# Two-tile maxima banks, a later inverse, and the first chunks' output work inside the last attention item

### Which function is being tuned?

```python
std_attn = softmax(where(mask, -inf, q @ k.T * scale));  std_out = std_attn @ v
geo_attn = softmax(where(mask, -inf, read_lines @ J_write.T * inc_scale));  geo_out = geo_attn @ geo_v
combined = (1 - gate) * std_out + gate * geo_out
x = layernorm(x + combined @ out_w + out_b)
x = layernorm(x + (silu(x @ wg.T) * (x @ wu.T)) @ wd.T)
```

### Which lines change?

- Tiles of maxima that together are at most 512 wide share one bank per head of the pair, and both are computed ahead of the standard score product; 34 slots hold one use of the banks each.
- The maxima are split into their two bf16 parts before the transpose, and one row DMA carries both parts.
- The inverse of the first batch's denominators is at step 18 of the ninth item, not 10.
- In the last item chunk 0 is weighed and mixed at steps 7 and 8, its output product runs in steps 13, 14 and 16 into the maxima's banks, and VectorE takes the sums and moments. Chunk 1 is loaded in the item before, weighed by GpSimd in the last item and mixed by VectorE; chunk 2 is loaded in the last item. The second buffers are laid into an operand set that is no longer used.
- The wait for the last stores of the attention outputs is at the start of the next stage's DMA queue, no longer at the end of `attend`.

```diff
-DEN_STEP = 10
+DEN_STEP = 18
+WEIGH_STEP = 7
+PRODUCT_AT = ((13, 0), (13, 1), (14, 0), (16, 0))
...
-    early = [f for qt in (1, 2) for f in fulls(qt)] + [cuts(qt, 3) for qt in (0, 1, 2)] + [cuts(2, 1)]
-    late = fulls(3)
-    both = {13: cuts(0, 0, 2), 16: cuts(1, 0, 2), 24: cuts(2, 0, 2), 27: cuts(0, 1) + cuts(1, 1),
-            32: cuts(3, 0, 2), 5: cuts(3, 1, 3)}
+    early = [cuts((qt, 0), (qt, 2)) for qt in (0, 1)] + [cuts((0, 1), (1, 1))] + fulls(1) + [cuts((1, 3))] + fulls(2)
+    early += [cuts((0, 3)), cuts((2, 3)), cuts((2, 1), (3, 1)), cuts((2, 0), (2, 2))]
+    late = [cuts((3, 3))] + fulls(3) + [cuts((3, 0), (3, 2))]
...
+        spare = sets[1]
         late = {
-            "att": [sb("att0", [P, 2, NK, CH])], "rr": [sb("rr0", [P, 2, NK, CH])],
+            "att": [sb("att0", [P, 2, NK, CH]),
+                    spare["v"][:, :, :].rearrange("p (k n j) w -> p k n (j w)", k=2, n=NK)],
...
# SyncE, item 14 (chunk 1), the last item (chunk 2), the end of attend
+                    q.wait_ge(pv_done, it * NPV)
+                    load_att(q, raw, rden, 1, 1, late)
+                    load_x(q, x, 1, 1, late)
...
+                if it == ITEMS - 1:
+                    q.wait_ge(late["mix_ready"], 1)
+                    load_att(q, raw, rden, 2, 0, late)
...
             store(ITEMS - 1, NQT - 1)
-            for i in range(2):
-                q.wait_ge(on_st[i], ITEMS * NQT // 2 * 16)
...
# SyncE, rows
-                    for i in range(2):
-                        ...
-                            q.dma_start(dst.rearrange("p (k t) -> p k t", t=P),
-                                        mrow[part][at:at + n, i, :]).then_inc(m_in[part], 16)
+                        at = (2 * kind + a) * 2 * n
+                        q.dma_start(dst.rearrange("p (k t) -> p k t", t=P),
+                                    mrow[part][at:at + 2 * n, :])\
+                         .then_inc(m_in[part], 16)
...
# GpSimd, in the last item
+                        if it == ITEMS - 1:
+                            residual(g, 0, 0, weights["out_b"], late)
+                            weigh(g, 1, 1, late, g_passed)
+                            residual(g, 1, 1, weights["out_b"], late)
...
# TensorE
+            def max_tiles_of(it, to, h):
...
+                at, last = 0, [None, None]
+                for u in MAX_IN[h]:
+                    qb, k0, w, _ = MAXT[u]
+                    for a in range(2):
+                        i = RING.place[h, a]
+                        if not at:
+                            bank_free(it, i)
+                        rows = slice(HALF * a, HALF * a + DOT_MAIN)
+                        last[a] = pe.matmul(mx[:, RING.bank[i], at:at + w], q_set[rows, 0, qb * P:(qb + 1) * P],
+                                            k_set[rows, 0, k0:k0 + w], start=True, stop=True)
+                        if u == MAX_IN[h][-1]:
+                            last[a].then_inc(mx_ready, 1)
+                    at += w
...
+def first_product(pe, tt, to, mix, wo, late):
+    for k in range(NK):
+        last = pe.matmul(to, mix[:, k, tt * P:(tt + 1) * P], wo[:, k, :], start=k == 0, stop=k == NK - 1)
+    last.then_inc(late["prod_ready"], 1)
...
# VectorE, turn
+                def highest(kind, maxima, rounded, done):
+                    v.tensor_reduce(out=top[part][:, kind, :, :], in_=mp[kind][:, :, blocks, :], axis=AX.X, op=ALU.max,
+                                    negate=True).then_inc(maxima, 1)
+                    v.wait_ge(maxima, nit + 1)
+                    v.tensor_copy(high[part][:, kind, :, :], top[part][:, kind, :, :]).then_inc(rounded, 1)
+                    v.wait_ge(rounded, nit + 1)
+                    v.tensor_copy(columns[:, kind, :, 0, :], high[part][:, kind, :, :])
+                    v.tensor_tensor(out=columns[:, kind, :, 1, :], in0=top[part][:, kind, :, :],
+                                    in1=high[part][:, kind, :, :], op=ALU.subtract).then_inc(done, 1)
...
-                v.tensor_copy(mrow[part][:, 0, :], src).then_inc(mrow_high[part], 1)
-                v.wait_ge(mrow_high[part], nit + 1)
-                v.tensor_tensor(out=mrow[part][:, 1, :], in0=src, in1=mrow[part][:, 0, :], op=ALU.subtract)\
-                 .then_inc(mrow_ready[part], 1)
+                v.tensor_copy(mrow[part][:, :], mx[0:8 * n, RING.bank[i], 0:P]).then_inc(mrow_ready[part], 1)
...
# VectorE, last item (the weighing was at s == 3)
+                        for tt in range(TT):
+                            if s == PRODUCT_AT[tt][0] + 1:
+                                first_sum(v, 0, 0, tt, mx[:, tt % MX_RING, 0:D], late)
+                        if s == PRODUCT_AT[-1][0] + 1:
+                            v.wait_ge(late["sums_ready"], TT)
+                            moments(v, 0, 0, late["sums"], late, v_passed)
+                            v.wait_ge(late["part_ready"], 1)
+                            mixed(v, 1, late)
...
# finish, TensorE
-            out_chunk(0, 0, True, False)
+            out_chunk(1, 1, False, True)
             turn_normed(0, 0, True)
             round_(0, 0, True, True)
...
# finish, VectorE
-            add_up(0, 0, FIRST, True)
             scales(1, 0, 1)
             normalise(0, 0, FIRST, True)
-            blend(1, 1, True)
             round_(0, 0, True, True, False, True)
```

More of the change, by code:

```diff
@@ L146, in max_places @@
         at = at[:next(n for n, h in enumerate(at) if (TURN[part] - h) % NPV == 1) + 1]
[L147 to L151, removed]
+        assert len(at) == len(mine)
+        for h, us in zip(at, mine):
+            out[h] = us
+            assert sum(MAXT[u][2] for u in us) <= CH
+    assert sorted(u for us in out for u in us) == list(range(NMT))
     return out
@@ L156 @@
 LEAD = TURN[LATE] + 1
+NTILE = 2 * sum(1 for us in MAX_IN if us)
 class Ring:
@@ L164, in __init__ @@
         for h in range(NPV):
-            for u in MAX_IN[h]:
+            if MAX_IN[h]:
                 for a in range(2):
-                    self.add((u, a), at % MX_RING, tiles, None)
+                    self.add((h, a), at % MX_RING, tiles, None)
                     at, tiles = at + 1, tiles + 1
@@ L333, in mixed, with weigh, first_sum, moments @@
                     in1=late["att"][par][:, DOT, :, :], op=ALU.add).then_inc(late["mix_ready"], 1)
+def weigh(g, c, par, late, passed):
+    g.wait_ge(late["att_in"][par], (c // 2 + 1) * 8 * 16)
+    g.sem_inc(passed, 1)
+    g.tensor_tensor(out=late["att"][par][:, :, :, :], in0=late["att"][par][:, :, :, :],
+                    in1=late["rr"][par][:, :, :, :], op=ALU.mult).then_inc(late["part_ready"], 1)
+def first_product(pe, tt, to, mix, wo, late):
+    for k in range(NK):
+        last = pe.matmul(to, mix[:, k, tt * P:(tt + 1) * P], wo[:, k, :], start=k == 0, stop=k == NK - 1)
+    last.then_inc(late["prod_ready"], 1)
+def first_sum(v, c, par, tt, source, late):
+    v.wait_ge(late["prod_ready"], c * TT + tt + 1)
+    if tt == 0:
+        v.wait_ge(late["xb_ready"], c + 1)
+    v.tensor_tensor(out=late["sums"][:, tt, :], in0=source, in1=late["x"][par][:, tt, :],
+                    op=ALU.add).then_inc(late["sums_ready"], 1)
+def moments(v, c, norm, sums, late, passed):
+    stat, mean_var, var_eps = late["stat"], late["mean_var"], late["var_eps"]
+    for tt in range(TT):
+        v.bn_stats(stat[:, norm, tt, :], sums[:, tt, :]).then_inc(late["stat_ready"][norm], 1)
+    v.wait_ge(late["stat_ready"][norm], (c + 1) * TT)
+    v.sem_inc(passed, 1)
+    for tt in range(TT):
+        last = v.bn_aggr(mean_var[:, norm, tt, :], stat[:, norm, tt, :])
+    last.then_inc(late["mv_ready"][norm], 1)
+    v.wait_ge(late["mv_ready"][norm], c + 1)
+    v.tensor_scalar(var_eps[:, norm, :], mean_var[:, norm, :, 1], EPS, None, ALU.add)\
+     .then_inc(late["var_ready"][norm], 1)
 def fix_rows(g, to, fixed, done):
@@ L773, in attend @@
         prob = [sb(f"prob{i}", [P, 2 * CH]) for i in range(NPROB)]
-        on = [sb(f"on{i}", [P, CH]) for i in range(2)]
+        on, on_st = late["on"], late["on_st"]
         mp = [sb(f"mp{i}", [P, 2, NKB, NQT]) for i in range(2)]
@@ L777, in attend @@
         negm = [sb(f"negm{p}", [P, P]) for p in range(2)]
-        mrow = [sb(f"mrow{p}", [4 * n, 2, P], BF16) for p, n in enumerate(PART_BLOCKS)]
+        top = [sb(f"top{p}", [P, 2, 2, n]) for p, n in enumerate(PART_BLOCKS)]
+        high = [sb(f"high{p}", [P, 2, 2, n], BF16) for p, n in enumerate(PART_BLOCKS)]
+        mrow = [sb(f"mrow{p}", [8 * n, P], BF16) for p, n in enumerate(PART_BLOCKS)]
         gsum = sb("gsum", [P, NC * TT])
@@ L791, in attend @@
         on_ready = sem("on_ready")
-        on_st = [sem(f"on_st{i}") for i in range(2)]
         mx_ready = sem("mx_ready")
@@ L798, in attend @@
         negm_ready = [sem(f"negm_ready{p}") for p in range(2)]
-        mrow_high = [sem(f"mrow_high{p}") for p in range(2)]
+        top_ready = [sem(f"top_ready{p}") for p in range(2)]
+        high_ready = [sem(f"high_ready{p}") for p in range(2)]
```

(100 more changed lines are left out.)

77 lines of the change are left out of this document (33 added, 44 removed).

### Where does the old version spend its time?

The page is one execution under the profiler, slowest core; times in us unless marked ns, Lnnn a source line. Parts: engine busy times, 40 slices in busy tenths (PEclk is TensorE's granted clock), DMA queues, the critical chain, the costliest instruction groups (busy, mean ns, idle before and its releaser), DMA issues. The chain is left out here.

```text
span 1852.8 us, 32056 instructions
## 1 busy us (share of the span) xinstructions
PE 1638.3 (88%) x11809; PEld 583.7 (32%) x11809; DVE 1078.2 (58%) x2557; ACT 1216.9 (66%) x1457; POOL 337.6 (18%) x479
## 2 busy tenths in 40 slices
PE   7896459998999999999969999999999856999998
PEld 4553212222222222222212222222222223655564
DVE  4775476666666666666646666676666214445433
ACT  3554407888888888889858888888988841112211
POOL 4332311111111111110202111111011113212000
PEclk9999658999999999999979999999999987999999
DMA  5664521221212212212121221211211014232000
GB/s 169 212 206 158 187 71 41 85 85 45 84 44 64 71 45 64 70 46 71 52 64 40 64 71 45 66 58 55 71 60 36 18 60 133 76 105 80 18 16 23
DMA packets 97372, 140.32 MB, mean 76 GB/s; under 512 B 8144, under 2 KB 66320, under 8 KB 95152
## 3 DMA queue, kind: packets, MB, share of 16 engines
q1 hardware_dynamic: 96000, 135.08, 22.2%
q0 software_dynamic: 624, 2.75, 0.5%
q10 hardware_dynamic: 576, 0.28, 0.1%
HBM read 81.96 MB, written 55.61 MB: 74 GB/s over the span
## 5 line engine op out<-in xcount | busy, mean ns | idle before, releaser
L1143 ACT ACTIVATE prob<-ex 128x1024 f32<-128x1024 f32 (+1 forms) x1152 | 1048.6, 979 | 219.2 <-PE ex L971 193.7
L1162 DVE TENSOR_REDUCE mp<-mx 128x1 f32<-128x512 f32 x768 | 491.9, 685 | 238.0 <-PE mx L1006 236.9
L1060 PE MATMUL pv<-prob,va 128*32 128x512 f32 (+3 forms) x5120 | 578.1, 542 | 0.4 <-POOL prob L943 0.4
L943 POOL TENSOR_SCALAR_AFFINE_SELECT prob<-prob 128x256 f32<-128x256 f32 (+1 forms) x384 | 186.4, 486 | 1060.2 <-ACT prob L1143 1055.0
L977 PE MATMUL ex<-dq,dk 34*128 34x512 bf16 (+7 forms) x2560 | 338.6, 350 | 27.2 <-ACT prob L1143 20.2
L1159 DVE CUSTOM_DVE_ANT_0 dull<-mx,mask_qk 128x384 f32<-128x384 f32 (+3 forms) x512 | 231.1, 489 | 132.4 <-PE mx L1006 129.4
L1006 PE MATMUL mx<-dk,dq 64*128 64x512 bf16 (+3 forms) x1280 | 257.1, 358 | 36.3 <-DVE mp L1162 21.4
L971 PE MATMUL ex<-gq,gk 38*128 38x512 bf16 (+3 forms) x1280 | 219.8, 356 | 37.8 <-ACT prob L1143 17.7
L971 PEld LDWEIGHTS ex<-gq,gk 38*128 38x128 bf16 x1280 | 56.7, 93 | 446.3 <-ACT prob L1143 383.6
L1490 ACT ACTIVATE sg<-pg 128x512 f32<-128x512 f32 x48 | 28.7, 597 | 247.5 <-PE pg L1430 247.4
L1060 PEld LDWEIGHTS pv<-prob,va 128*32 128x32 f32 x5120 | 114.4, 109 | 220.8 <-issue 195.4
(11 more groups left out here) (98 smaller groups left out, 904.2 us busy)
## 6 DMA issues: line engine op xcount, KB each, us to landing
values<-vn SPq DMA_DIRECT2D x32, 512.0 KB, 5.2
va<-values SPq DMA_DIRECT2D x16, 1024.0 KB, 18.1
raw<-on SPq DMA_DIRECT2D x64, 256.0 KB
parts_dot<-sp SPq DMA_DIRECT2D x32, 384.0 KB, 5.0
dq<-parts_dot SPq DMA_DIRECT2D x96, 128.0 KB
dk<-parts_dot SPq DMA_DIRECT2D x96, 128.0 KB
att<-raw SPq DMA_DIRECT2D x32, 256.0 KB
rr<-rden SPq DMA_DIRECT2D x32, 256.0 KB
```

Of the source, the lines that this page charges most:

```text
L943: g.affine_select(out=cut, in_=cut, compare_op=ALU.is_ge, fill=0.0, base=0, pattern=[[0, nb], [1, P]], channel_multiplier=-1).then_inc(mas ...
L1060: last = pe.matmul(pv[blk * VW:(blk + 1) * VW, CH - w:CH], sets[which]["v"][:, kb, blk * VW:(blk + 1) * VW], prob[UNIT_AT[s, j, kind] % NP ...
L1143: act.activation(prob[n % NPROB][:, :].rearrange("p (b c) -> p b c", b=2)[:, :, 0:w], ex[:, n % 2, :].rearrange("p (b c) -> p b c", b=2)[: ...
L1162: return v.tensor_reduce(out=to, in_=source, axis=AX.X, op=ALU.max)
```

### How fast was the old version?

| what | value |
| --- | --- |
| median of 3 runs | 1853.19 us |
| the profiled execution, its own time / its span | 1854.49 us / 1852.8 us |
| TensorE busy | 1638.3 us, 88% |
| ScalarE busy | 1216.9 us, 66% |
| VectorE busy | 1078.2 us, 58% |
| GpSimd busy | 337.6 us, 18% |
| mean granted TensorE clock | 0.952 of full speed |

### What did the forecast say?

Three things were taken to set the time: the wait for the softmax sums, bank waits in two-tile slots, and the change of stage. 18 + 12 + 25 + 5 - 2 = 58 us off gave 1795 us, range 1774 to 1819 us.

### What happened to the run time?

The kernel now needs 3.1% less time.

The changed kernel takes 1793.45 us (median of 4 runs, 1791.5 to 1796.1) against 1852.21 us for the kernel before, measured beside it: a ratio of 0.9688, with a 95% interval of 0.9664 to 0.9712, 58.8 us less. The profiled execution took 1791.5 us with a span of 1789.8 us, 63.0 us shorter than the span profiled before.

What follows compares the result with a forecast made beforehand.

Steps and rivals of the forecast that it cites:

- The wait for the denominators: Ninth item: inverting at step 18 removes TensorE's 16.27 us stand and the slower matmuls after it; 18 us off.
- The shared banks: Six two-tile slots per item: less waiting for a bank gives about 0.13 us back in each, 12 us over 15 items.
- Fewer row DMAs buy nothing, since they already have slack: Row DMAs of the items: issuing fewer gains no time, because they already have slack.
- The change of stage: Attention to next stage: hidden products 25 us sooner, no last-store wait 5 us, sixteen small matmuls in last item cost 2 us.
- The rival: Both maxima tiles ahead of dot scores starve ScalarE, 0.15 us in each slot, 77 us, giving 1872 us; slower: 0.02.

### Why was the prediction right, and where its terms were not?

The forecast was 1795 us, 58 us less than before; 1793.45 us and 58.8 us less were measured. That they agree within 2 us is in part luck: between the two profiled executions the difference is 63.0 us, and terms that were too small and too large cancelled. The main causes of the measured outcome are three that add up, as forecast: the stage of the output network begins its hidden products 28.3 us sooner after the last turn of the maxima, the one item with the inverse of the denominators is 18.8 us shorter (94.0 to 75.2 us), and the other items and what lies ahead of them give some 13 us (1.0 us in each undisturbed item, less what waits at the starts of items take back, and 2.9 us ahead of the first full item). Of these 2.9 us, 2.2 us had been won before the first item began, and with only an order of DMAs exchanged in the changed kernel all but 0.3 us of them were gone, so it is not clear that they belong to the change. Tried alone in the kernel before, the three parts took off 24.6, 12.5 and 15.4 us.

- **The wait for the denominators.** The forecast took 18 us off for moving the inverse from step 10 to step 18, and argued with TensorE's stand of 16.3 us and the slower matmuls behind it. The size held for the item in the change as a whole (18.8 us, 1 us of it from the shared banks), but the argument missed a step: moved alone, the inverse gave only 8.9 us, because its store stood in SyncE's queue ahead of the rows for the next item, and TensorE stood 9.26 us at that item's start. The change moves the store to the next item too: with both moved, the item went from 94.0 us to 77.1 us and the kernel gained 12.5 us. The forecast did not name the store.
- **The shared banks.** The forecast had slots with two tiles longer than slots with one because of the wait for a second bank, and gave back 0.13 us of 0.40 us, a share for which it gave no reason. The mechanism was right: the waits of the maxima's weight loads for VectorE fell from 21.7 us to 2.0 us, and such slots became as short as the others. But the 0.40 us (2.39 against 1.99 us) was the largest of six; the six gave 0.21 to 0.38 us each, 0.28 us in the mean, and twice the forecast: 1.7 us in an item instead of 0.8 us. The forecast had nothing for what the longer work of VectorE at the two turns costs, and that took 0.6 us back. What is left is 1.05 us in an item, some 16 us in fifteen. With the banks and the paired rows alone 15.4 us were measured, against the 12 us of the term: two sizes that were off, one against the other.
- **"Fewer row DMAs buy nothing, since they already have slack".** This step failed in its reason. There was no slack: nine items of the kernel before already began with TensorE waiting for rows, 11.2 us in all, and in the changed kernel it was twelve, 0.5 us to 3.5 us each and 18.8 us in all, for rows that were issued behind six operand loads. The outcome was as said, by another way: with four row DMAs instead of eight the last one was out 2 to 3.5 us sooner after the turn, but the items that waited began no sooner after it. They began 11.8 to 13.4 us behind VectorE's last copy of the maxima, before 11.4 to 12.3 us, the two longest waits of either kernel left aside. With the rows issued ahead of these loads the changed kernel took 1774.18 us, 19.3 us less, and fourteen of fifteen items 72.9 us. The moment at which an item starts was set by the order in SyncE's queue, not by TensorE. The Trainium skill, in DMA: Bandwidth & Descriptors, section Queues, rings and completion order, says that on each DMA engine descriptors are consumed in the order of the ring; the trace agrees, with rows that an item awaited until 9.1 us after their issue behind the loads, where ahead of them 8.2 us were enough.
- **The change of stage.** The forecast gave 25 us for the hidden products, 5 us for the wait for the last store, less 2 us for the small products in the last item, 28 us in all; the trace has 28.3 us. Its parts: TensorE resumes 1.5 us instead of 8.2 us after the last store is issued (6.7 us), the first hidden product follows 12.0 us instead of 37.4 us later (25.4 us), and the way from the last turn of the maxima to the last store grew from 56.5 us to 60.3 us (3.8 us, not 2), in the four slots of the last item that now hold an output product. The forecast had 10 us from the resumption to the hidden products and 2 us for the lower clock, and the 12.0 us measured are that sum by luck. Without another cause it would have been too much: the normalisation took 4.24 us instead of 1.38 us while GpSimd weighed the next chunk, and with GpSimd held back until it was done, the hidden products came 7.7 us after the resumption, where the granted clock was back at 1.00 after some 4 us and had stayed at 0.50 for 7 us with GpSimd at work.
- **Behind the first hidden product** the forecast had no gain, and there were 3.1 us. Before, GpSimd's weighing (4.55 us from 1558.57 us) fell on the normalisation of chunk 1, three of whose instructions took 5.23 us; the hidden products then waited 1.96 us for VectorE and ran at 2.59 us and 3.02 us for four instead of 1.88 us. After the change that normalisation took 1.05 us for three and the products went on at 1.88 us. That this is the whole of the 3.1 us was not tried.
- **The rival** was that both tiles ahead of the standard scores would starve ScalarE by 0.15 us in each slot. Slots with one tile kept 1.97 us to 1.99 us and those with two came down to that, so nothing of it was seen.

What stays open: the parts tried alone add up to 52.5 us and not 58.8. With the stage's part alone the fifteen items were 4.0 us longer, 3.2 us of it in items in which nothing was moved, and waits at the starts of items differ from kernel to kernel; how the difference divides was not tried. Neither was how much the paired rows give without the shared banks.

### What carries over to other kernels?

When work is moved to a later point, look at what stands behind its result in every queue: a store that waits in order holds up all DMAs issued after it, and here 7.7 of the 16.9 us that an item could gain were lost to one. When a change shortens the compute of a loop whose next turn needs a small, late transfer, issue that transfer ahead of the bulk loads that nobody needs yet; one exchange of order was worth 19.3 us here, a third of what the whole change gave. And before work of GpSimd is started at the head of a stage, see whether VectorE's work on the critical path falls into it; here that cost 4.3 us.

### What did the runs show of the hardware?

- Some of VectorE's instructions stood still while GpSimd worked. Four tensor-scalar operations on f32 tiles, each 0.40 us, took 4.24 us when GpSimd's two-input multiplication of 4.51 us had started 1.4 us before; the first of them took 3.27 us and ended about when GpSimd did (1481.9 and 1481.8 us). With GpSimd starting after them they took 1.38 us. In the kernel before, one of the same operations took 4.59 us when GpSimd's started just ahead of it. Others went on beside GpSimd at their usual length: a reciprocal of 4 elements in a partition in 0.18 us, and additions with one operand from PSUM in 0.42 us. The Trainium skill, in SBUF — State Buffer, section SBUF: two separate sides, calls the port pair that the two share an exclusive lock, so that whichever starts first holds it for the whole instruction; of VectorE's operations it names those in a two-port mode or with two SBUF inputs. If the normalisations run in such a mode, the first is blocked to the end of GpSimd's operation by that rule and the other three are not, and the trace agrees.
- Small row transfers reached their semaphore late when bulk loads were issued just before: from the last issue to the start of an item that waited it was 7.8 us to 10.0 us in the changed kernel, against 1.2 us (from 967.56 to 968.75 us) in the kernel where only the inverse was moved and the loads had been issued over 13 us earlier.
- TensorE's granted clock was 0.62 of full speed from 925 to 950 us in the kernel before, where TensorE stood for 16.3 us, and a slot's eight value products took 1.93 us instead of 1.07 us until about 955 us; from 945 to 950 us it was 0.50. That is the lower of its two levels (1.2 GHz), and it made the stand dearer than the wait alone: the item took 94.0 us, 20.1 us more than an undisturbed one, for a stand of 16.3 us.
